# Self attention in chunks of four heads with its output made already transposed, and reciprocals of the sums alone

## The edit

In the second phase the four heads of a group are now `4c` to `4c + 3` (a chunk), whose rows of `qkT` are the four strips of 32 partitions. The score products go round the four strips, each head into a bank of its own (four banks instead of three). The products with the values swap their operands: the values are the weights, and head `q` writes 32 partitions by 224 columns, transposed, the four heads side by side on the partitions. `Ob`, the transposes `oT` and their copies are gone; instead each chunk has its sums inverted (112x8), spread by a copy to 112x8x32, transposed on TensorE (`r`), copied out by ScalarE (`Rbb`) and multiplied in by VectorE (`oTs`). In the third phase the reciprocal of the 112x4 sums repeated 64 times becomes a reciprocal of 112x4 and a copy that spreads it, placed behind the copies of the transposed exponentials.

```diff
+        def b_ups():
+            o = []
+            for c in range(4):
+                o += named(("up", 8))[2 * c:2 * c + 2] + [("r", c - 2)] * (c >= 2)
+            return o
+        B_TAIL = [("r", 2), ("r", 3)]
...
-            for q in range(1, 4):
-                o += [("s", (q, i)) for i in range(3)] + [("p", (q - 1, i)) for i in range(3)]
+            for c in range(1, 4):
+                o += [("s", (c, i)) for i in range(4)] + [("p", (c - 1, i)) for i in range(3)]
...
+            def b_weights(it, c):          # ScalarE
+                past(act, b_["oT_done"], it * 4 + c)
+                from_bank(it, ("r", c), Rbb, lambda v: v[:, 0:S])
...
-                    for t in range(TB):
-                        from_bank(it, ("oT", t), oTs[:, :, t * TP:(t + 1) * TP],
-                                  lambda v: v[:, 0:KD * TP].rearrange("p (k m) -> p k m", k=KD))
+                    for c in range(2, 4):
+                        b_weights(it, c)
...
+            def b_scores(it, c):           # TensorE
+                banks = [bd_free(it, ("s", (c, q))) for q in range(4)]
+                for t in range(TB):
+                    w = TP * (t + 1)
+                    for q in range(4):
+                        rows = slice(32 * q, 32 * q + 32)
+                        mm = pe.matmul(psum[0:TP, banks[q], t * TP:t * TP + w], qkT[rows, c, 0, t * TP:(t + 1) * TP],
+                                       qkT[rows, c, 1, 0:w], start=True, stop=True)
+                        if t:
+                            mm.then_inc(b_["bd_full"], 1)
...
-                for c in range(4):
-                    h = 4 * c + q
-                    heads = slice(h * DHS, (h + 1) * DHS)
-                    pe.matmul(psum[0:TP, 6, heads], PTq[:, q % 2, c, :], vb[:, 0, heads], start=True, stop=True)
-                    for k in range(2):
-                        mm = pe.matmul(psum[0:TP, 7, heads], PTq[:, q % 2, 4 + 2 * c + k, :], vb[:, k, heads],
-                                       start=k == 0, stop=k == 1)
+                for k in range(TB):
+                    for q in range(4):
+                        h = 4 * c + q
+                        mm = pe.matmul(psum[32 * q:32 * q + 32, 6 + c % 2, k * TP:S],
+                                       vb[:, k, h * DHS:(h + 1) * DHS],
+                                       PTq[:, c % 2, 3 * q + 2 * k:3 * q + 2, :] if k == 0 else
+                                       PTq[:, c % 2, 3 * q + 2, :], start=k == 0, stop=k == TB - 1)
                 mm.then_inc(b_["pt_done"], 1)
+
+            def b_weights(it, c):
+                pe.wait_ge(b_["rden_ready"], it * 4 + (c + 1))
+                bank = ba_free(it, ("r", c))
+                for t in range(TB):
+                    mm = pe.transpose(psum[:, bank, t * TP:(t + 1) * TP],
+                                      rdenb[:, c % 2, 4 * t:4 * t + 4, :].rearrange("p a d -> p (a d)"),
+                                      ident[0:TP, 0:TP])
+                mm.then_inc(b_["ba_full"], 1)
...
+                        if c >= 2:         # TensorE, after the two ups of chunk c
+                            b_av(it, c - 2)
+                            b_weights(it, c - 2)
+                        if c >= 1:
+                            b_turn_p(it, c - 1)
...
-                        pe.wait_ge(b_["av_emptied"], it * 3 + (2 + t))
-                        for k in range(KD):
-                            mm = pe.transpose(psum[:, bank, k * TP:(k + 1) * TP], Ob[:, t, k * 128:(k + 1) * 128],
-                                              ident[0:TP, 0:TP])
...
+            def b_scores(it, c):           # VectorE
+                for q in range(4):
+                    name = ("s", (c, q))
+                    dve.wait_ge(b_["bd_full"], BD.at(it, name))
+                    for t in range(TB):
+                        n, w = 8 * c + 4 * t + q, TP * (t + 1)
+                        at, to = t * TP, (3 * q + t) * TP
+                        V.tensor_tensor_reduce(Sq[:, c % 2, to:to + w], psum[0:TP, BD.bank(it, name), at:at + w],
+                                               cm[t], 1.0, FAR, ALU.add, ALU.min, nmin[:, n:n + 1]
+                                               ).then_inc(b_["s_min"], 1)
+                dve.wait_ge(b_["s_min"], it * 32 + (8 * c + 8))
+                dve.sem_inc(b_["bd_emptied"], 4)
...
+            def b_sum(it, c):
+                dve.wait_ge(b_["exp_b"], it * 32 + (8 * c + 8))
+                V.reciprocal(rsumb[:, 8 * c:8 * c + 8], den[:, 8 * c:8 * c + 8]).then_inc(b_["rsum_ready"], 1)
+            def b_spread(it, c):
+                dve.wait_ge(b_["rsum_ready"], it * 4 + (c + 1))
+                V.tensor_copy(rdenb[:, c % 2], rsumb[:, 8 * c:8 * c + 8].unsqueeze(2).to_broadcast([TP, 8, DHS])
+                              ).then_inc(b_["rden_ready"], 1)
+            def b_normal(it, c):
+                dve.wait_ge(b_["pt_done"], it * 4 + (c + 1))
+                dve.wait_ge(b_["ba_emptied"], BA.at(it, ("r", c)))
+                V.tensor_tensor(oTs[:, c, :], psum[:, 6 + c % 2, 0:S], Rbb, ALU.mult).then_inc(b_["oT_done"], 1)
...
-                V.reciprocal(rdenc, denc[:, 4 * hp:4 * hp + 4].unsqueeze(2).to_broadcast([TP, 4, DH1])).then_inc(c_["c_rden"], 1)
+                V.reciprocal(rsumc[:, 4 * hp:4 * hp + 4], denc[:, 4 * hp:4 * hp + 4]).then_inc(c_["c_rsum"], 1)
+            def c_spread(it, hp):
+                dve.wait_ge(c_["c_rsum"], it * HP + (hp + 1))
+                V.tensor_copy(rdenc, rsumc[:, 4 * hp:4 * hp + 4].unsqueeze(2).to_broadcast([TP, 4, DH1])
+                              ).then_inc(c_["c_rden"], 1)
...
                         if n >= 1:
                             c_turned(it, n - 1)
+                        if n >= 2 and n % 2 == 0:
+                            c_spread(it, (n - 2) // 2)
```

More of the change, by code:

```diff
@@ L224, in build @@
         gTb = rb(128, KH, S)
-        oTs = gTb[:, 0:KD, :]
         xmb = rb(TP, TB, D)
@@ L237, in build @@
         attn_end = rb.at
-        Ob = rb(TP, TB, D)
+        oTs = rb(128, KD, S)
+        Rbb = rb(128, S)
+        rdenb = rb(TP, 2, 8, DHS)
         nmin = rb(TP, 32)
-        den = rb(TP, TB, HS)
-        rden = rb(TP, TB, HS)
+        den = rb(TP, 32)
+        rsumb = rb(TP, 32)
         lg = rb(TP, TB, 8)
@@ L271, in build @@
         denc = rc(TP, 16)
+        rsumc = rc(TP, 16)
         rdenc = rc(TP, 4, DH1)
@@ L368, in build @@
         names_b = ("l_b l_bup l_bdown anb_ready b_rstd ba_full ba_emptied bd_full bd_emptied s_min exp_b pt_done "
-                   "av_emptied xnb_ready rms_pool hnb_ready gate_exp gate_dve down_done o_done")
-        names_c = ("l_c l_cbo l_ccxT l_cmask c_rstd c_tables xc_ready ca_full cs_full cs_min exp_c c_rden "
+                   "rsum_ready rden_ready oT_done xnb_ready rms_pool hnb_ready gate_exp gate_dve down_done o_done")
+        names_c = ("l_c l_cbo l_ccxT l_cmask c_rstd c_tables xc_ready ca_full cs_full cs_min exp_c c_rsum c_rden "
                    "cav_full c_norm cmask_ready cout")
@@ L551, in build, with chunks @@
                    A_BACK1 + A_BACK2, A_BACK1 + A_BACK2)
-        BA = Order((4, 5), named(("aT", 2), ("qk", 4), ("v", 2), ("oT", 2)),
-                   named(("aT", 2), ("qk", 4), ("hT", 2), ("v", 2), ("gate", 2), ("up", 8), ("oT", 2)),
+        def b_ups():
[4 more added lines that the diff above has]
+        B_TAIL = [("r", 2), ("r", 3)]
+        BA = Order((4, 5), named(("aT", 2), ("qk", 4), ("v", 2), ("r", 4)),
+                   named(("aT", 2), ("qk", 4), ("hT", 2), ("v", 2), ("gate", 2)) + b_ups() + B_TAIL,
                    named(("hT", 2), ("gate", 2), ("up", 8)))
-        def quads(down):
-            o = [("s", (0, i)) for i in range(3)]
-            for q in range(1, 4):
-                o += [("s", (q, i)) for i in range(3)] + [("p", (q - 1, i)) for i in range(3)]
+        def chunks(down):
+            o = [("s", (0, i)) for i in range(4)]
+            for c in range(1, 4):
+                o += [("s", (c, i)) for i in range(4)] + [("p", (c - 1, i)) for i in range(3)]
             return o + [("p", (3, i)) for i in range(3)] + [("down", i) for i in range(TB)] * down + \
                 [("o", i) for i in range(TB)]
-        BD = Order((0, 1, 2, 3), quads(False), quads(True), named(("down", 2)))
+        BD = Order((0, 1, 2, 3), chunks(False), chunks(True), named(("down", 2)))
         def turned_pair(n):
@@ L1184, in b_values, with b_exp @@
                     from_bank(it, ("v", t), vb[:, t, :], lambda v: v[0:TP, :])
[L1186 to L1195, removed]
-                    h = 4 * c + q
-                    act.activation(s, s, ACT.Exp, bias=nmin[:, n:n + 1], scale=-1.0,
-                                   accum_out=den[:, t, h:h + 1]).then_inc(b_["exp_b"], 1)
+            def b_exp(it, c):
+                for q in range(4):
+                    for t in range(TB):
+                        n, at, w = 8 * c + 4 * t + q, (3 * q + t) * TP, TP * (t + 1)
```

(140 more changed lines are left out.)

## The computation

```python
def attn(x, qkv_w, o_w):                       # second block
    qkv = (x @ qkv_w.T).reshape(b, s, 3, 16, 32).transpose(2, 0, 3, 1, 4)
    q, k, v = (qkv[0], qkv[1], qkv[2])
    a = jnp.einsum('bhqd,bhkd->bhqk', q, k) * hd ** (-0.5)
    a = jax.nn.softmax(jnp.where(triu_mask, -1000000000.0, a), axis=-1)
    out = jnp.einsum('bhqk,bhkd->bhqd', a, v).transpose(0, 2, 1, 3).reshape(b, s, d)
    return out @ o_w.T
...
sim = jnp.einsum('bihd,bjhd->bhij', q, k) * scale   # third block, 750 keys
attn = jax.nn.softmax(jnp.where(mask, sim, max_neg), axis=-1)
out = jnp.einsum('bhij,bjhd->bihd', attn, v).reshape(b, n, 512)
return out @ W_o + b_o
```

## The kernel as it stood

| what | before |
|---|---|
| median of 3 runs (lowest, highest) | 3282.64 us (3278.38, 3283.22) |
| profiled execution, its span | 3284.17 us, 3282.4 us |
| TensorE products busy, share of the span | 2746.2 us, 84% |
| VectorE busy | 1574.6 us, 48% |
| ScalarE busy | 1003.9 us, 31% |
| GpSimd busy | 707.7 us, 22% |
| granted TensorE clock, mean | 0.904 |
| 1859 to 1968 us, one step of the second phase: TensorE, VectorE, ScalarE busy | 107.12, 27.64, 41.19 us of 109; clock 1.00 |
| 2800 to 2900 us, in the third phase: TensorE, VectorE, ScalarE busy | 91.70, 54.17, 34.02 us of 100; clock 1.00 |

### One profiled run, no edit

How to read it: one execution, slowest core, us unless ns; L and a number is a source line. 1 busy time by engine, 2 the same in 40 slices (tenths; PEclk the granted TensorE clock), 3 DMA queues, 4 the chain that set the end, 5 groups by cost and what they waited for, 6 DMA issues and landing times.

```text
span 3282.4 us, 35565 instructions
## 1 busy us (share of the span) xinstructions
PE 2746.2 (84%) x11236; PEld 1691.2 (52%) x11236; DVE 1574.6 (48%) x3171; ACT 1003.9 (31%) x2004; POOL 707.7 (22%) x560
## 2 busy tenths in 40 slices
PE   5366767777659999979999999999888999999685
PEld 2343433333334444447777677766655555555442
DVE  7949999999920111012222222222055444444666
ACT  1013433443322111113344234423132323333352
POOL 2424656655550121120000000000031210000002
PEclk9556788888889999987999999999899999999898
DMA  4000000000030000020000000000101100000001
GB/s 152 0 30 30 30 30 30 30 30 14 15 142 28 9 12 8 6 108 1 1 1 0 0 0 0 0 0 30 53 33 50 51 15 15 15 14 1 0 1 45
DMA packets 39692, 84.37 MB, mean 26 GB/s; under 512 B 3896, under 2 KB 14776, under 8 KB 38568
## 3 DMA queue, kind: packets, MB, share of 16 engines
q1 hardware_dynamic: 39592, 83.21, 7.6%
HBM read 79.53 MB, written 3.67 MB: 25 GB/s over the span
## 4 chain that ended last, share of the span: by engine, by line
PE 61%; issue 17%; DVE 16%; ACT 2%; POOL 2%; DMA 1%; DVEq 1%; SPq 0%; ACTq 0%; POOLq 0%
PE psum L1550 7%; PE psum L1663 7%; PE psum L1652 6%; PE psum L1537 6%; PE psum L1819 4%; PE psum L1792 4%; PE psum L1591 3%; DVE arena L1928 3%; PE psum L1614 2%; PE psum L1761 2%; PE psum L1714 2%; PE psum L1600 2%; PE psum L1639 2%; PE psum L1737 2%; PE psum L1811 2%
## 5 line engine op out<-in xcount | busy, mean ns | idle before, releaser
L1550 PE MATMUL psum<-arena 128*112 128x512 f32 x512 | 223.5, 597 | 0.7 <-ACT arena L1129 0.7
L1663 PE MATMUL psum<-arena 128*112 128x512 f32 x512 | 223.2, 594 | 0.6 <-ACT arena L1154 0.6
L1154 ACT ACTIVATE arena<-psum 128x448 f32<-128x448 f32 (+3 forms) x176 | 74.5, 446 | 474.8 <-PE psum L1707 277.1
L1652 PE MATMUL psum<-arena 128*128 128x224 f32 x1024 | 203.2, 358 | 0.0
L1652 PEld LDWEIGHTS psum<-arena 128*128 128x128 f32 x1024 | 192.8, 191 | 8.5 <-issue 8.2
L1537 PE MATMUL psum<-arena 128*128 128x448 f32 x512 | 194.7, 542 | 0.8 <-ACT arena L1121 0.8
L990 ACT ACTIVATE arena<-psum 112x512 f32<-112x512 f32 (+4 forms) x192 | 100.8, 559 | 309.2 <-PE psum L1475 99.7
L2143 DVE TENSOR_TENSOR arena<-psum,X 112x512 f32<-112x512 f32 x16 | 11.1, 692 | 378.6 <-PE psum L1550 378.6
L1294 ACT ACTIVATE arena<-arena 112x750 f32<-112x750 f32 x128 | 116.7, 913 | 228.7 <-DVE arena L2294 228.7
L901 POOL TENSOR_TENSOR arena<-mvt 112x2 f32<-112x2 f32 x8 | 1.5, 194 | 833.4 <-DVE mvt L2261 833.4
L2294 DVE CUSTOM_DVE_ANT_0 arena<-psum,arena 112x750 f32<-112x750 f32 x128 | 114.8, 935 | 131.1 <-PE psum L1737 131.1
(11 more groups left out here) (261 smaller groups left out, 5302.2 us busy)
## 6 DMA issues: line engine op xcount, KB each, us to landing
arena<-in_ctxT SPq DMA_DIRECT2D x16, 1125.0 KB, 5.5
arena<-in_ctx SPq DMA_DIRECT2D x8, 1125.0 KB
arena<-in_L_xattn_W SPq DMA_DIRECT2D x1, 4096.0 KB, 12.3
arena<-in_L_ffn_up_wT SPq DMA_DIRECT2D x1, 4096.0 KB, 12.3
arena<-in_L_ffn_down_wT SPq DMA_DIRECT2D x1, 4096.0 KB, 13.3
X<-in_x SPq DMA_DIRECT2D x4, 896.0 KB, 10.5
arena<-in_L_xattn_W SPq DMA_DIRECT2D x1, 3584.0 KB, 12.4
arena<-in_x SPq DMA_DIRECT2D x16, 224.0 KB, 2.5
```

Source lines behind the costliest of these rows:

```text
L1550: mm = pe.matmul(psum[0:TP, 4 + t % 2, :], gT[:, k, t * TP:(t + 1) * TP], w2[:, k, :], start=k == 0, stop=k == KH - 1)
L1652: mm = pe.matmul(psum[:, bank, j * S:(j + 1) * S], wup[:, k, m * 128:(m + 1) * 128], hTb[:, k, :], start=k == 0, stop=k == KD - 1)
L1663: mm = pe.matmul(psum[0:TP, bank, :], gTb[:, k, t * TP:(t + 1) * TP], wd0[:, k, :], start=k == 0, stop=k == KH - 1)
```

## On the chip

The kernel now needs 3.3% less time.

The changed kernel takes 3173.16 us (median of four runs, 3169.59 to 3175.78) against 3282.11 us (3278.38 to 3283.22). The ratio is 0.9669, with a 95% interval of 0.9653 to 0.9686: 109 us less.

What follows compares the result with a forecast made beforehand. TensorE was taken to bound the second phase (busy 107.1 of 109 us a step), VectorE and TensorE alternating in the third; 54 us plus 26 us gave 80 us less, 3203 us, range 3160 to 3242.

Steps and rivals of the forecast that it cites:

- products on disjoint parts of the array overlap: TensorE, read from third-phase rows: 24 records of 224 columns alternating output halves take 2.49 us, 0.104 us each.
- Scores, the term that missed most: Second phase, score products: four strips bring 0.155 us a record to 0.10, saving 0.9 us a chunk, 3.5 us a step.
- Value products: Second phase: 16 wider records overlapping four ways take 1.0 us instead of 2.4 for 24, saving 5.5 us a step.
- The end of a step: Second phase: the wait for ScalarE's copy ahead of the output product goes, saving about 1 us; eight transposes replace eight.
- The new waits for banks: Second phase, scores of chunks 2 and 3: waiting for three copies to empty banks costs 1.2 us twice, 2.5 us a step.
- The first step of the second phase: Start of the second phase: only part of a full step's 7.5 us gain, counted at about 1.5 us.
- The third phase: Third phase: a four-column reciprocal and a copy behind the transposed copies remove 0.8 us idle per pair, 26 us in all.
- the count of 32 pairs: Third phase: the 0.8 us saving was taken to hold for all 32 pairs, giving 26 us.
- The rival that named a slower kernel: Second phase: no added strip overlap, bank waits costing 3 us a step net; third phase gives nothing: 3307 us, slower 0.03.

## Afterwards

### Why the prediction was right in direction and low in size

The prediction said 3203 us, in a range of 3160 to 3242; 3173.16 us was measured. It forecast 80 us less, and 109 came. The time lies in the range, with terms missed both ways: the scores came out 22 us too small over seven steps and the first step of the phase 15 us too small, the third phase 7 us too large.

**The main cause is overlap of small products on different strips of 32 partitions of the TensorE array, in the causal attention.** With the scores of all four heads put on one strip, in the same order, sizes and banks, the kernel took 3260.55 us; with the value products on one output strip 3223.04 us; with both 3330.84 us, above the 3282.11 us of the kernel before. By the rows of a full step the two overlaps take 13.2 us off TensorE (6.7 for the scores, 6.5 for the value products), and the other changes there cost 2.3. Not all that the edited kernels lose is overlap: with the scores on one strip part of it is half clock, told in the last section. That products on disjoint parts of the array overlap was forecast, and was right. The Trainium skill's "TensorEngine Tiling (Array Packing)", section "Theoretical Speedup", gives up to 4 times for a dimension of at most 32. The scores got 3.2 times (2.48 to 0.78 us for 16 records) and the value products 3.4 times (2.40 on one strip to 0.71 on four), in agreement with that bound.

**Scores, the term that missed most.** The prediction put four strips at 0.10 us a record, from the cross attention, where score records alternate between two strips at 0.19 us for 375 columns and value records between two output halves at 0.104 us for 224. That gave 3.5 us a step. Measured were 0.05 us a record and 6.7 us a step (9.92 to 3.24 us). The two-strip rows were not scaled to four strips and to a mean of 168 columns: 0.104 us × 168/224 × 2/4 is 0.039 us, nearer than 0.10, though below what was measured.

**Value products.** Forecast was 5.5 us a step for the swap of operands with overlap; the step's rows give 6.5 (9.36 to 2.84 us). Here the term was nearly right. With the swap kept and the overlap taken away, 16 records take 2.40 us a chunk, as long as the 24 of before (2.34): the swap is the means to reach four output strips, and no gain in itself.

**The end of a step.** The forecast was about 1 us for the dropped wait ahead of the output product, with eight transposes replaced by eight. In a full step it nets to nearly nothing: the output product and what stood before it got 1.26 us shorter (8.13 to 6.87 us), the four pairs of new transposes cost 1.36 us (0.34 each).

**The new waits for banks.** The scores now need four banks that the transposes have just filled; the forecast was 2.5 us a step. Two pauses came, ahead of the third and fourth scores, with 1.1 us of idle time each. Transposes and pause together take 2.26 us there, where the transposes alone took 1.15, so 2.2 us a step. This was right.

Together a full step is 6.7 + 6.5 + 1.26 − 1.36 − 2.2 = 10.9 us shorter by these rows; 109.2 to 98.1 us, 11.1, was measured, and 7.5 forecast. Over seven steps that is 25 us of the miss.

**The first step of the second phase**, which has attention but no feed-forward part, was counted at about 1.5 us and gave 16.7 (77.9 to 61.2 us). This step of the forecast failed too. TensorE runs at a mean granted clock of 0.67 there in the kernel before; two of its four quads' scores cost 4.75 us instead of 2.48, and a quad's values about 4.5 instead of 2.3. The runs show how much of it is overlap: with scores and values both on one strip the first step takes 71.2 us, so taking the overlap away gives back 10.0 of the 16.7 (with the scores alone on one strip it takes 67.6, with the values alone 61.8). Of the other 6.7 us about half lies at the end, where waits, transposes and output product took 11.6 us and now waits and output product take 8.1; where the rest comes from stays open.

**The third phase.** Forecast 26 us; with that phase exactly as before the kernel took 3191.86 us, so it gave 18.7. The rate was right: 0.8 us for each of four pairs, 3.2 us a step, and a steady step fell from 85.8 to 82.6. The step that failed was the count of 32 pairs. The last five sequences gave what the rate says. The first three, in which VectorE also takes maxima of freshly loaded weights, took 277.6 us in the kernel before and 277.3 after; with the third phase put back in the changed kernel they took 279.9, so the new reciprocal is worth 2.6 us there and not 9.6 (12 pairs at 0.8 us). The second step grew (95.7 to 102.9 us, with waits of up to 4.75 us for VectorE) while the ones around it shrank (88.7 to 86.5 and 93.2 to 87.9). With the third phase put back it took 99.9, so 4.2 us of the growth come from something else in the changed kernel and 3.0 with the new reciprocal; what causes either was not separated by a run.

**The rival that named a slower kernel**, 3307 us, needed four strips that overlap no more than the quads did, and a third phase that gives nothing. The strips overlap, and the third phase gives 18.7 us; its conditions did not hold. With the overlap taken out, though, the kernel does come to 3330.84 us, beyond the 3307.

### What to carry to other kernels

Where a product uses 32 partitions or 32 output columns, lay the independent ones out over the four strips of the array, and swap operands if that is what makes the narrow side the output partitions; price them by dividing a measured overlapping row by strips and columns, not by the nearest row as it stands; here that gives 0.039 us a record, a lower bound to the 0.049 measured. Price the first step of a phase by its own rows too, where the clock is lower. A reciprocal of a broadcast costs per element written (1.75 us for 112x256 against 0.17 us for 112x4 and 0.28 us for the copy that spreads it): take it of the distinct values, spread by a copy, and put the copy behind the work that TensorE waits for. When a stage frees more than it costs, look at the bank order: here 2.2 us a step went to scores that need four banks just when transposes fill them.

### What the runs showed of the hardware that was not expected

Overlap does not need neighbouring records to alternate. With the four records of a head one behind another on their strip, then the next head's, 16 records took 0.79 us instead of 0.78 and the kernel 3172.77 us. The Trainium skill's "TensorE: Matmul & The Clock Gate", section "The mechanism", speaks of a 64-deep reorder window, in which a weight load for a row group that does not conflict is pulled ahead of products in flight; this run agrees with looking ahead over several places. The value products overlap too, 2.40 to 0.71 us, although all of them use the same 112 input partitions and differ in the output strip alone.

Taking the overlap away from the scores cost more than their time. With the scores on one strip, a full step took 109.9 us, 11.8 more than with four strips, of which the scores' own 1.7 us × 4 explain 6.8. The rest is half clock: the granted clock of the step was 0.95, and the 32 `up` records behind a group of scores took up to 9.20 us instead of 6.25, at a granted clock of 0.68. Over seven full steps that makes about 48 us of overlap and 35 us of clock, an estimate from this one step (the steps took 106.5 to 111.6 us); with 6.4 us from the first step it accounts for the 87 us. With the value products on one strip it stayed at 1.00 (step of 104.85 us). But the kernel before also had each group's scores on one strip, 2.48 us of them, and a clock of 1.00 in all its steady steps. It had no pauses of 1.1 us ahead of the third and fourth scores. These may be what tips it in the run with the scores on one strip, where 2.92 us of scores and 9.20 us of `up` products follow one; but this is not shown, and the dip behind the first scores of the same step (7.93 us) has no such pause right ahead of it. What sets it off stays open.
